# A decoder's quaternion memory layer: two of the four component products of each quaternion product move from VectorE to GpSimd

**Profiler page.** One profiled execution on the slowest core, in us unless ns is written; L12 is line 12 of the kernel. 1 busy time (PEld: TensorE's weight loads), 2 busy tenths in 40 slices (PEclk: granted clock), 3 DMA queues, 4 the chain that ended last, 5 costly groups with the idle time before them and its releaser, 6 DMA issues. The chain is left out here.

```text
span 4280.3 us, 61600 instructions
## 1 busy us (share of the span) xinstructions
PE 3502.6 (82%) x19866; PEld 1838.6 (43%) x19866; DVE 2356.4 (55%) x3830; ACT 1866.7 (44%) x3293; POOL 440.0 (10%) x478
## 2 busy tenths in 40 slices
PE   6999974877999999999999966399954799998453
PEld 3766652461233323332333315266632466666311
DVE  6334422637777767776777711144456565653586
ACT  3544432503666666666666641122221334333132
POOL 0011120020010101101010112500032000000001
PEclk8999987986999999999999986699976899999775
DMA  7434426565633443344333106211124021111100
GB/s 218 111 87 84 90 48 235 181 156 100 102 50 44 64 50 54 50 52 58 47 49 51 29 11 230 73 46 45 46 80 163 5 67 51 36 38 39 45 30 35
DMA packets 274529, 326.42 MB, mean 76 GB/s; under 512 B 79288, under 2 KB 228160, under 8 KB 271922
## 3 DMA queue, kind: packets, MB, share of 16 engines
q1 hardware_dynamic: 258994, 275.27, 28.9%
q0 software_dynamic: 15232, 47.20, 4.0%
HBM read 220.84 MB, written 100.66 MB: 75 GB/s over the span
## 5 line engine op out<-in xcount | busy, mean ns | idle before, releaser
L1276 DVE TENSOR_REDUCE xa_half_max<-xa_pA 128x1 f32<-128x801 f32 (+1 forms) x1024 | 977.0, 987 | 421.3 <-PE xa_pA L1141 373.4
L1238 ACT ACTIVATE xa_probs<-xa_pB 128x512 f32<-128x512 f32 (+1 forms) x1664 | 921.6, 596 | 493.7 <-PE xa_pB L1151 489.3
L1151 PE MATMUL xa_pB<-xa_qx,xa_kx 99*128 99x512 bf16 (+1 forms) x1664 | 640.0, 389 | 60.3 <-ACT xa_probs L1238 24.0
L1141 PE MATMUL xa_pA<-xa_kx,xa_qx 96*128 96x512 bf16 (+2 forms) x2048 | 540.4, 346 | 65.2 <-DVE xa_half_max L1276 35.7
L1163 PE MATMUL xa_pO<-xa_probs,xa_v 128*32 128x512 f32 (+1 forms) x3328 | 510.3, 606 | 4.3 <-issue 4.3
L1151 PEld LDWEIGHTS xa_pB<-xa_qx,xa_kx 99*128 99x128 bf16 (+1 forms) x1664 | 161.8, 98 | 675.3 <-ACT xa_probs L1238 437.8
L1141 PEld LDWEIGHTS xa_pA<-xa_kx,xa_qx 96*128 96x128 bf16 x2048 | 190.1, 100 | 229.9 <-DVE xa_half_max L1276 82.8
L1622 PE MATMUL et_p<-ek_w,et_xT 128*128 x568 | 258.2, 598 | 1.2 <-ACT et_xT L1660 1.1
L765 DVE TENSOR_REDUCE wa_negmax<-wa_pA 128x4 f32<-128x768 f32 x128 | 122.3, 958 | 245.0 <-PE wa_pA L603 242.2
L2049 PE MATMUL mx_pS<-mx_cn,mx_pT 128*128 128x256 f32 (+1 forms) x832 | 192.8, 390 | 13.8 <-ACT mx_probs L2171 13.8
L2029 PE MATMUL mx_pS<-mx_cT,mx_qk 128*128 128x512 f32 (+1 forms) x512 | 183.2, 510 | 7.0 <-ACT mx_qk L2118 7.0
(11 more groups left out here) (321 smaller groups left out, 5127.3 us busy)
## 6 DMA issues: line engine op xcount, KB each, us to landing
xa_kx<-kx_parts SPq DMA_DIRECT2D x192, 200.1 KB, 7.4
kx_parts<-pc_parts SPq DMA_DIRECT2D x64, 303.0 KB, 3.1
wa_kq<-k_parts SPq DMA_DIRECT2D x192, 72.0 KB
mx_cT<-in_cT SPq DMA_DIRECT2D x8, 1601.0 KB
vx<-pc_vs SPq DMA_DIRECT2D x50, 256.0 KB
wa_qq<-q_parts SPq DMA_DIRECT2D x192, 64.0 KB
xa_qx<-qx_parts SPq DMA_DIRECT2D x192, 64.0 KB, 7.9
xa_v_raw<-vx SPq DMA_DIRECT2D x32, 384.0 KB
```

Of the source, the lines that this page charges most:

```text
L1141: mm = pe.matmul(pA[h][:, at - lo:at - lo + w], qx[0:SPLIT, hg, j, qt * P:(qt + 1) * P], kx[0:SPLIT, hg, j, at:at + w], start=True, stop=True)
L1151: pe.matmul(pB[j % 2][0:m, :], kx[0:ROWS_B, hg, j, kt * P:kt * P + m], qx[0:ROWS_B, hg, j, :], start=True, stop=True).then_inc(scored, 1)
L1238: act.activation(probs[0:m, at, :], pB[j % 2][0:m, :], ACT.Exp).then_inc(exped, 1)
L1276: dve.tensor_reduce(half_max[:, qt, j, h:h + 1], pA[h][:, 0:HALF[h + 1] - HALF[h]], AX.X, ALU.max, negate=True).then_inc(half_maxed, 1)
```

**Old kernel.**

- time, median of 3 runs (lowest, highest): 4278.07 us (4277.4, 4279.56)
- the profiled execution's own time, and its span: 4281.9 us, 4280.3 us
- busy over the span: TensorE, VectorE, ScalarE, GpSimd: 82%, 55%, 44%, 10%
- the merged phase, from first key product to last scores' units: about 3270 to 3910 us
- values times a key component, 128x1024, line 2286, 32 of them: median 1218 ns
- memory times a key component, 128x1024, line 2303, 32 of them: median 1220 ns
- GpSimd's inverse root in the phase, line 2455, 24 of them: mean 1009 ns
- GpSimd's idle time in the phase before these: 730.4 us in all

**Computes.**

```python
def quat_mul(q1, q2):
    r1, i1, j1, k1 = (q1[..., 0], q1[..., 1], q1[..., 2], q1[..., 3])
    r2, i2, j2, k2 = (q2[..., 0], q2[..., 1], q2[..., 2], q2[..., 3])
    r = r1 * r2 - i1 * i2 - j1 * j2 - k1 * k2
    i = r1 * i2 + i1 * r2 + j1 * k2 - k1 * j2
    j = r1 * j2 - i1 * k2 + j1 * r2 + k1 * i2
    k = r1 * k2 + i1 * j2 - j1 * i2 + k1 * r2
    return jnp.stack([r, i, j, k], axis=-1)
...
keys = (x @ Wk.T + bk).reshape(B, L, N_QUAT, 4)
keys = keys / jnp.maximum(jnp.linalg.norm(keys, axis=-1, keepdims=True), NORM_EPS)
values = (x @ Wv.T + bv).reshape(B, L, N_QUAT, 4)
bound = quat_mul(values, keys)
memory = jnp.cumsum(bound, axis=1)
retrieved = quat_mul(memory, quat_conj(keys)).reshape(B, L, D)
retrieved = retrieved / jnp.sqrt(positions)[None, :, None]
# layernorm, projection and residual follow; then, on its result, cross attention on the context:
scores = jnp.einsum('bqd,bkd->bqk', qp, kp) * scale
probs = jax.nn.softmax(scores, axis=-1)
ctx = jnp.einsum('bqk,bkd->bqd', probs, vp)
```

**Change tried.** In `multiply_values` and in `multiply_memory` VectorE keeps components 0 and 1, and GpSimd makes components 2 and 3, into the same planes of `M`. GpSimd starts on the values when VectorE has the unit keys and stands at its own products, and on the memory when the cumulative sum is copied out of PSUM. VectorE waits for GpSimd's second product before it combines. The copies of a new batch's keys and values now wait for the combination (`bound_ready`) in place of the products. Everything else is as it was.

```diff
@@ scalar: copies
                         if k == 0:
-                            after(act, k_multiplied, b)
+                            after(act, bound_ready, b)
@@ vector
             def multiply_values(b):
-                for c in range(4):
+                dve.sem_inc(khat_ready, 1)
+                for c in (0, 1):
                     ins = dve.tensor_tensor(per_tile(M[:, c, :, :]), values,
                                             per_tile(khat[:, b % 2, :, c:c + 1]).to_broadcast(by_four), ALU.mult)
                 ins.then_inc(k_multiplied, 1)
@@ bind
                 dve.wait_ge(k_multiplied, b + 1)
+                dve.wait_ge(k_pool_multiplied, b + 1)
                 quat_combine(dve, chain, work, M, False, bound_ready)
@@ retrieve
+                dve.wait_ge(r_pool_multiplied, b + 1)
                 quat_combine(dve, chain, work, M, True, ret_ready)
@@ gpsimd
+            def multiply_values(b):
+                pool.wait_ge(khat_ready, b + 1)
+                after(pool, ret_ready, b)
+                for i, c in enumerate((2, 3)):
+                    pool.tensor_tensor(per_tile(M[:, c, :, :]), kv[:, :, 1, :].rearrange("p t (n c) -> p t n c", c=4),
+                                       per_tile(khat[:, b % 2, :, c:c + 1]).to_broadcast(by_four), ALU.mult)\
+                        .then_inc(k_pool_multiplied if i else k_pool_half, 1)
+                    pool.wait_ge(k_pool_multiplied if i else k_pool_half, b + 1)
+            def multiply_memory(b):
+                for k in range(PAIRS):
+                    wait_used(pool, ("sum", b, k))
+                pool.wait_ge(bound_ready, b + 1)
+                for i, c in enumerate((2, 3)):
+                    pool.tensor_tensor(M[:, c, :, :], memory[:, :, :].rearrange("p t (n c) -> p (t n) c", c=4),
+                                       khat[:, b % 2, :, c:c + 1].to_broadcast([P, BQ, 4]), ALU.mult)\
+                        .then_inc(r_pool_multiplied if i else r_pool_half, 1)
+                    pool.wait_ge(r_pool_multiplied if i else r_pool_half, b + 1)
+            multiply_values(0)
+            multiply_memory(0)
             roots(0, 0)
+            multiply_values(1)
             roots(1, 0)
             for b in range(B + 1):
                 roots(2, b - 2)
+                multiply_memory(b + 1)
                 roots(0, b + 1)
+                multiply_values(b + 2)
                 roots(1, b + 1)
```

More of the change, by code:

```diff
@@ L1899, in memory_and_context @@
                              "summed", "mixed_ready", "passed"))
+        khat_ready, k_pool_multiplied, r_pool_multiplied = (sem(n) for n in ("khat_ready", "k_pool_multiplied", "r_pool_multiplied"))
+        k_pool_half, r_pool_half = sem("k_pool_half"), sem("r_pool_half")
         block = ctx.enter_context(nc.Block())
@@ L2456, in roots, with per_tile @@
                 pool.wait_ge(rstd_ready[i], b + 1)
+            by_four = [P, QT, NQ, 4]
+            def per_tile(ap):
+                return ap.rearrange("p (t n) c -> p t n c", t=QT)
+            def multiply_values(b):
+                if not 0 <= b < B:
+                    return
+                pool.wait_ge(khat_ready, b + 1)
[6 more added lines that the diff above has]
+            def multiply_memory(b):
+                if not 0 <= b < B:
+                    return
+                for k in range(PAIRS):
[8 more added lines that the diff above has]
+            multiply_memory(0)
             roots(0, 0)
+            multiply_values(1)
             roots(1, 0)
```

**Estimate beforehand.** The prediction took TensorE as the limit, fed by the chain through the memory product. Nine sets, each 2.7 us longer, made 24 us; less about 2 us for overlapping stalls, 22 us slower: 4300 us, range 4288 to 4313.

**After the run.** The edit hardly moved the run time (+0.42%).

The kernel after takes 4294.46 us (median of 7 runs, 4291.92 to 4301.62) against 4278.07 us (7 runs, 4275.68 to 4282.06). The ratio is 1.0042, with a 95% interval of 1.003 to 1.0053: it became slower by 18 us by the ratio (0.0042 x 4278), 16.4 us by the medians.

The account below looks back on a forecast made before the run.

Parts of the forecast that it names:

- The forecast of taking turns: Four products of a set: VectorE and GpSimd alternate when both fetch two SBUF operands; 2 x 1.16 + 2 x 2.50 us.
- The size of one set: Four products of values or memory, two on each engine: 7.3 us, 2.7 us more than before.
- the chain has no slack in all seven later batches: Merged phase: a late combination delays maximum, exponential and TensorE's weighted sum; 2.7 us for each of seven later batches' memory.
- the products of the values: First batch's values in the prologue cost 2.7 us; later ones precede a wait for TensorE, have slack, give or cost little.
- nine places: Two in the prologue (first batch's values and memory), one memory for each of seven later batches: 9 x 2.7 = 24 us.
- the 2 us that were taken off for overlapping stalls: Whole sum: about 2 us off the 24 for stalls overlapping with ones already there, leaving 22 us.

**Why the prediction was right.**

**The main cause.** VectorE and GpSimd don't multiply side by side here. When both read two operands from SBUF, one stands until the other's instruction is through: a VectorE product of 1.22 us takes 3.4 us when it meets one of GpSimd. Two products of VectorE (1.16 us each) and two of GpSimd (some 2.3 us each) thus come one after another, and the set takes 6.83 us where VectorE alone took 4.67 us. With GpSimd making one product of four, the set took 5.69 us, though neither engine's own share is over 3.5 us, and the kernel became slower by 0.28% (interval 0.16% to 0.40%). The longer set is paid for where TensorE waits for what follows it, in the prologue and in the first and last batches of the merged loop: of the 17.1 us lost from the start of the phase to the end, 6.5 lie in the prologue, 5.8 in the first two batches and 3.2 in the last that has memory work; the four batches between lost 0.5, and the last 1.1 came behind them.

**The forecast of taking turns was right.** It was read from an earlier phase of the same launch, where a VectorE product of two SBUF inputs took 2.70 us while GpSimd ran, and an operation with one input in PSUM 0.68. The changed kernel shows the same pair: 2.12 and 0.68 us. The Trainium skill, "SBUF — State Buffer", section "Who interferes with whom", says that a VectorE instruction with two SBUF inputs contends with a GpSimd instruction that reads SBUF, and that the loser is fully blocked rather than slowed. By that rule the set would be the plain sum of its four products; the trace agrees (2 x 1.16 + 2 x 2.3 = 6.9, measured 6.83).

**The size of one set was over.** The prediction took 7.3 us for it, 2.7 more than before; it was 2.16 more. It had divided a stretch of 20.03 us by its eight GpSimd instructions, 2.50 us each, but the stretch also held waits for VectorE and the time between instructions; the median of the eight was 2.35 us. The GpSimd product that nothing blocked took 2.35 us. The Trainium skill, "GPSIMD Engine Reference", section "4.1 Engine selection", calls GpSimd about twice as slow for elementwise operations with two inputs; 2.35 against 1.22 us is in line with that.

**The step that failed: that the chain has no slack in all seven later batches.** The prediction went from the memory's products through the combination to the maximum of the scores, and from there to the exponential and TensorE's weighted sum, and took every link to wait for the one before. The maximum did start right when the scores were done, 0.04 us after, so whatever delays the combination delays it; that held, it came 1.67 us after the scores. But the exponential behind it had slack of its own. In a middle batch it started 4.30 us after TensorE began the next projections, before and after alike, since ScalarE makes the copies of the projections and transposes first. Before, the maximum was done at 3613.51 and the exponential began at 3615.77: 2.26 us of slack, more than the delay. Over sixteen units of 128 tokens in the middle (four batches) the kernel lost 0.5 us. With GpSimd's share in the middle batches alone, the phase came to its end 2.3 us later in the trace, of which 1.0 us lies in the last batch, where that kernel gives GpSimd nothing. Its time was longer by 6.9 us, with an interval of 2.6 to 11.2, which excludes neither a small cost nor the 11 us of five full delays; that the middle costs little rests on the traces.

In the first and in the last batch the slack is missing: the scores come 2.07 and 4.72 us after the first product, against 7.80 in the middle. And the delay reached TensorE by another way than the one forecast. ScalarE scales the combined product before it copies the transposed probabilities that TensorE's next transposes need; with the combination late, TensorE's wait for this copy grew from 1.90 to 4.03 us in the first batch and from 0.31 to 2.49 us in the last. With GpSimd's share at these two ends alone the kernel lost 9.4 us (4.3 to 15.0).

**The step that was left out: the products of the values.** The prediction held them to cost little in the loop and counted only the first in the prologue. But VectorE's next sum of two SBUF inputs runs into GpSimd's second product and took 2.12 us in place of 0.69, in the prologue (the second batch's values) and in the first batch, where the maximum then started 0.7 us after its scores and TensorE waited 1.60 us for the normalized rows. In the second batch it took 2.13 us, later 0.9; with one product on GpSimd in place of two it took 0.69 everywhere. With the share in the prologue alone the first maximum of scores came 6.05 us later (2.2 for the first values, 2.2 for the first memory, 1.4 here, and a small rest); that kernel lost 6.9 us (2.1 to 11.2).

**The clock took a share, part of it not shown to come from the change.** In the first batch the weighted sum behind TensorE's longer wait took 6.63 us, against 5.91 before, at a granted clock of 0.85 against 0.97, that is, with more of it at 1.2 in place of 2.4 GHz. With GpSimd's share at the two ends alone, where the wait is as long, it took 6.54 us, in the three other altered kernels 5.85 to 5.96: 0.7 us of the first batch's loss. In the last batch TensorE was busy for 4.99 us of the 10 us around the longer wait (7.40 before), and in the 10 us after them the granted clock was 0.63 (0.83 before). The weighted sum there took 8.61 us, against 7.57 before and 5.78 at full clock: 1.0 us of the last batch's 3.2. But with the share in the middle batches alone, where this batch is as before, it took 8.58 us too, and with the share at the two ends 7.74. So of the 3.2 us 2.2 are the delayed chain; that the other 1.0 comes from the change isn't shown.

So 22 us were forecast and 16.4 measured, 17.1 by the traces: the engines' taking turns and the direction were right. That the size came so near is in part luck: nine places were counted of which five cost next to nothing, each was put at 2.7 in place of 2.16 us, and the values and the clock, which weren't counted, made up for some of it. No row stands behind the 2 us that were taken off for overlapping stalls.

**What to carry to other kernels.**

Giving elementwise work with two SBUF inputs to GpSimd relieves VectorE only if VectorE has something else to do meanwhile that doesn't read two SBUF inputs; for halves of one and the same step the times add up, and the slower engine's are the longer ones. Look for a place in the kernel before where both engines run, and compare the duration of VectorE's instruction there with its usual one. And follow a delay through to the limiting engine, by every engine that it passes: that one link of a chain begins at the very moment when its input is ready doesn't say that the next link waits for it. In this kernel the batches at the ends of the software pipeline, where TensorE has less other work, are where the longer chain was paid for.

**What the runs showed of the hardware.**

VectorE and GpSimd alternate when both have products of two SBUF inputs at hand. In the set of two products each, which took 6.83 us, neither held the other off for longer than one instruction: VectorE's products took 1.22 us or, with one GpSimd product before them, 3.4 us, and GpSimd's 2.35 us or 3.2 to 3.4 us. The profile counts this standing as busy time: that is how VectorE's busy time rose from 2356.4 to 2360.5 us while half of its products were taken away.
